# Layer-0 attention: the maxima's products in front of the scores in TensorE's order

## The edit

In each unit of a step TensorE issues the block of maxima first and the block of scores second; before, it was the other way round. No instruction is added or dropped, and the other engines' programs are as they were.

```diff
                     for p in range(PAIRS):
                         for v in range(UNITS):
                             s, pair = score_pair(time, p), max_pair(time, p)
-                            if s is not None:
-                                scores(s, v)
                             if pair is not None:
                                 maxima(m, pair, v)
                                 m += 1
+                            if s is not None:
+                                scores(s, v)
                             if v == 2 and value_group(time, p) is not None:
                                 for kt in range(TT):
                                     values(value_group(time, p), kt)
```

## The computation

```python
x = L0_attn_x                                    # (8, 512, 128)
x = x + _L0_attn_ref(_layernorm(x), W_DKV, W_UK, W_UV, W_UQ, W_O)
x = x + _L0_ffn_ref(_layernorm(x), ...)
x = x + _L1_attn_ref(_layernorm(x), ...)
x = x + _L1_ffn_ref(_layernorm(x), ...)

def _L0_attn_ref(x, W_DKV, W_UK, W_UV, W_UQ, W_O):
    c_kv = x @ W_DKV
    k, v = heads(c_kv @ W_UK), heads(c_kv @ W_UV)
    q = heads(x @ W_UQ)
    scores = einsum('bqhd,bkhd->bhqk', q, k) / sqrt(8)
    probs = softmax(where(causal, scores, -inf), axis=-1)
    return einsum('bhqk,bkhd->bqhd', probs, v).reshape(b, t, d) @ W_O
```

## The kernel as it stood

| | |
|---|---|
| time, median of 3 runs (lowest to highest) | 1660.5 us (1654.52 to 1661.58) |
| the profiled execution: its time, its span | 1665.24 us, 1663.5 us |
| mean granted TensorE clock of that execution | 0.896 |
| busy: PE, DVE, ACT, POOL | 1309.4, 899.7, 785.1, 841.8 us |
| from 60 to 420 us (layer-0 attention), each 60 us: PE busy | 52.97 to 55.12 us |
| the same stretches: DVE, ACT, POOL busy | 38.29 to 45.16, 39.14 to 45.00, 19.91 to 33.53 us |

### One profiled run, no edit

How to read it: one execution, slowest core, us unless ns; L and a number is a source line. 1 busy time by engine, 2 the same in 40 slices (tenths; PEclk the granted TensorE clock), 3 DMA queues, 4 the chain that set the end, 5 groups by cost and what they waited for, 6 DMA issues and landing times. The chain is left out here.

```text
span 1663.5 us, 24888 instructions
## 1 busy us (share of the span) xinstructions
PE 1309.4 (79%) x8240; PEld 594.5 (36%) x8240; DVE 899.7 (54%) x1553; ACT 785.1 (47%) x1567; POOL 841.8 (51%) x1019
## 2 busy tenths in 40 slices
PE   3789999998658914999999999999998740079892
PEld 1344444444347801222222222222222240068882
DVE  3667777676112237777767777777765051022223
ACT  1466766667323421666555656566555210033340
POOL 4233544454434411676757676767565406734441
PEclk9999999999669955999999999999999955589996
DMA  4333333231047541322212222222211104147776
GB/s 108 62 98 94 89 87 97 65 84 34 14 137 201 159 124 35 67 59 54 65 47 59 54 65 47 66 48 66 47 28 28 40 1 129 50 115 205 194 197 169
DMA packets 144573, 140.87 MB, mean 85 GB/s; under 512 B 24112, under 2 KB 118768, under 8 KB 141392
## 3 DMA queue, kind: packets, MB, share of 16 engines
q1 hardware_dynamic: 129440, 120.89, 29.3%
q0 software_dynamic: 7104, 14.66, 2.6%
q10 hardware_dynamic: 7920, 3.93, 0.9%
HBM read 98.17 MB, written 40.47 MB: 83 GB/s over the span
## 5 line engine op out<-in xcount | busy, mean ns | idle before, releaser
L1118 POOL TENSOR_TENSOR A_prob_sums<-A_probs 128x1024 f32<-128x1024 f32 x128 | 301.9, 2358 | 193.8 <-ACT A_probs L1283 172.3
L1174 DVE TENSOR_REDUCE A_neg_max<-A_work 128x2 f32<-128x1024 f32 x256 | 311.9, 1221 | 123.0 <-PE A_work L1391 121.7
L1283 ACT ACTIVATE A_probs<-A_scores 128x512 f32<-128x512 f32 x512 | 277.7, 596 | 189.9 <-PE A_scores L1380 186.0
L1405 PE MATMUL A_o<-A_probs,A_v 128*64 128x512 f32 x1024 | 276.6, 619 | 2.4 <-ACT A_ctxT L1292 2.4
L1929 ACT ACTIVATE F_hT<-F_hp,F_w 128x256 f32<-128x256 f32 x252 | 105.2, 470 | 272.1 <-PE F_hp L1897 270.7
L644 ACT ACTIVATE A_probs<-A_scores 128x512 f32<-128x512 f32 (+1 forms) x384 | 179.8, 522 | 81.8 <-PE A_scores L731 80.8
L1992 POOL DMA_INDIRECT results<-F_ys,F_xs x126 | 121.3, 963 | 172.6 <-DVE F_ys L1952 149.4
L1886 PE MATMUL F_tp<-identf,F_xs 128*128 128x128 f32 x126 | 26.5, 296 | 140.9 <-DMA F_xs<-x_slots 140.9
L1391 PE MATMUL A_work<-k_stack,q_stack 48*128 48x512 bf16 x512 | 105.2, 391 | 34.1 <-DMA k_stack<-qk_scratch 28.8
L1897 PE MATMUL F_hp<-F_xsT,F_w 128*128 128x256 f32 x504 | 124.8, 392 | 0.2
L550 DVE TENSOR_REDUCE A_neg_max<-A_work 128x8 f32<-128x1024 f32 x64 | 78.3, 1224 | 86.1 <-PE A_work L749 86.1
(11 more groups left out here) (243 smaller groups left out, 2013.2 us busy)
## 6 DMA issues: line engine op xcount, KB each, us to landing
A_recip<-A_recips SPq DMA_DIRECT2D x64, 256.0 KB, 4.0
F_w<-in_L_ffn_w SPq DMA_DIRECT2D x63, 258.0 KB
F_w<-in_L_ffn_w SPq DMA_DIRECT2D x63, 256.0 KB
qk_scratch<-A_qk_parts SPq DMA_DIRECT2D x64, 192.0 KB, 3.1
k_stack<-qk_scratch SPq DMA_DIRECT2D x192, 64.0 KB
x_slots<-zero SPq DMA_DIRECT2D x16, 520.0 KB, 3.6
F_xs<-x_slots SPq DMA_DIRECT2D x63, 130.0 KB
q_stack<-qk_scratch SPq DMA_DIRECT2D x32, 192.0 KB
```

Of the source, the lines that this page charges most:

```text
L1118: pool.tensor_tensor(PS[:, s % 3, c], PT[:, n % RING], PT[:, n % RING + 1], ALU.add)\
L1174: dve.tensor_reduce(M[:, g % 2, v, 2 * i:2 * i + 2], WORK[:, m % 2], AX.X, ALU.max, negate=True).then_inc(w_free, 1)
L1283: act.activation(PT[:, n % RING, half, :], S[:, half, :], ACT.Exp, scale=scale).then_inc(exp_done, 1)
L1405: i = pe.matmul(O[DV * half:DV * half + DV, :], V[:, kt, at:at + DV], PT[:, n % RING, half, :], start=(kt == 0), stop=(kt == TT - 1))
```

## Measured

New time over old: 1.0222, so slower.

The changed kernel takes 1695.22 us (median of four runs, 1689.74 to 1700.99) against 1660.61 us before (median of four): ratio 1.0222, 95% interval 1.0181 to 1.0263, slower by some 35 us. The profiled execution took 1690.74 us, span 1689.0 us; its mean granted clock is 0.888 (0.896 before).

A forecast was written before the change was run, and what follows sets the result against it. TensorE's fixed order, with the loop from scores to exponents and back, was taken to bound the kernel; 11 us from three steps of eight in seven rounds, plus a few, made some 14 us: 1675 us, range 1660 to 1692 us.

The forecast's parts named there:

- the first maxima leave the stretch in which ScalarE works through the exponents: From first to last scores, some 2.7 us paced by ScalarE: the first maxima (0.93 us) move out, in front of the scores.
- The sum: Steps paced by ScalarE: 3 x 7 x 0.54 = 11 us, plus a few microseconds from the remaining steps: some 14 us.
- As more waiting in front of scores: Where ScalarE sets the pace, the step grows by 0.54 us, which appears as longer waits of TensorE ahead of scores.
- the third maxima, moved into the stretch, give back 0.39 us: Between first and last scores: the third maxima (0.39 us) move in, set against the 0.93 us that move out.
- the net figure of 0.54 us a step: Growth of each step paced by ScalarE: 0.93 us of first maxima less 0.39 us of third maxima.
- the way to the other side: Where TensorE sets the pace, maxima in front fill waits for exponents; a fifth of 46.8 us regained gives about 1651 us.
- the two waits that the prediction counted here: ScalarE waiting 1.04 and 1.96 us for scores mid-step because small jobs fill TensorE; there the exchange was to cost little.

## Afterwards

### Why the prediction was wrong

The kernel became slower, as forecast, but by 34.6 us (1660.61 to 1695.22 us) where 14 were forecast, and 1695 us lies above the range of 1660 to 1692 us. The main cause of the measured outcome is the first block of maxima in front of the first scores, and it costs twice over: directly by making ScalarE wait, some 12 to 15 us, and through TensorE's clock, which falls to 1.2 GHz more often (100 us of layer-0 attention instead of 57 us), some 19 to 22 us.

- That the first maxima leave the stretch in which ScalarE works through the exponents, so that they run while ScalarE is idle: right. With only that block in front of its scores the kernel took 1703.84 us, the whole cost and more; with only the other two in front, 1672.91 us.
- The sum, 11 us from three steps of eight and a few more from the others, 14 us: right in size for the order alone. With both orders' waits filled with products that nobody reads, the kernels took 1667.44 and 1652.13 us, 15.3 us apart, and a round of eight steps wholly at full clock took 48.09 us against 46.43 us, 1.66 us more, or 12.4 us in 7.5 rounds. Its make-up was luck in part: five steps of eight grew, not three, by 2.2 us together, and two gave 0.56 us back.
- **The step that failed: the sum ended there, with waiting as the only cost.** "As more waiting in front of scores" was taken as the end of the chain, and the clock had no term. The longer waits were followed by more time at half clock: 100 us of layer-0 attention instead of 57 us, and those 57 us stood in the trace of the kernel before. In the step p = 5 of a round, just before one fall (196.44 to 200.20 us) TensorE was busy 2.54 of 3.76 us; from 200.20 to 207.00 us the granted clock was 0.50. Filling the waits of the steps p = 5 to 7 with products that nobody reads brought 1695.22 us down to 1680.28 us, and filling one more place (p = 3), where VectorE is waited for, to 1667.44 us. At full clock these products changed nothing: the same round took 47.31 us without them and 47.29 us with them. Taking the difference of the two orders' filled kernels for the order's share, 34.6 - 15.3 = 19 us, over half of the cost, go with the clock; taking the 12.4 us of the rounds at full clock, 22 us.
- That the third maxima, moved into the stretch, give back 0.39 us: wrong in the step that shows it, though the net figure of 0.54 us a step was met there, which is luck. In the step p = 5 the transposes that follow wait for ScalarE's copy and start 2.79 to 2.80 us after the first exponents in either order, so those maxima were hidden before as well. The step grew from 3.95 to 4.50 us, and did so too without the third maxima's move; so the 0.93 us of the first maxima must have replaced some 0.4 us of other waiting, which no line shows by itself.
- That maxima in front fill waits where TensorE sets the pace, which was the way to the other side: this happens, but with a net gain in one step of eight. At full clock the step p = 2 went from 7.79 to 7.26 us; five steps grew by 0.24 to 0.55 us. Of the two waits that the prediction counted here, 1.04 and 1.96 us, only the first stands at full clock. The second lies in a step with a mean granted clock of 0.74, and is 0.19 us in the same step at full clock.

On the clock, the Trainium skill, page "TensorE: Matmul & The Clock Gate", section "Part 1: The HAM clock gate", says that the throttled state is the default and that activity releases it. The traces agree: with the same products, and with others that nobody reads in the waits, the steps p = 5 and 6 of a round stay at a granted clock of 1.00 where they read 0.82 and 0.68.

What stays open: with only the second and third blocks in front the kernel took 13 us more than before, and its trace shows only some 2 us of them. The 19 to 22 us of the clock are differences of runs, and the filled kernels of the two orders still spend 39 and 22 us at half clock. Nor do the runs show when exactly the clock falls: one round of the changed kernel, in the same order, ran wholly at full clock.

### What to carry to other kernels

In an in-order engine that trades data with a slower one, put its independent work between the request and the answer, not ahead of the request; whether a block there is free depends on what ends the next wait, so look at that before counting anything as given back. When a change lengthens TensorE's waits, add a term for its clock: compare stretches at granted clock 1.00 to get the cost of the order, and count the half-clock time apart. Where TensorE waits in every round, products that nobody reads can be cheaper than the half clock: three a round in one place made the kernel before 0.5% faster.

### What the runs showed of the hardware

The clock fell without any long standstill. The longest single wait of TensorE between 180 and 207 us of the changed kernel, with two falls in it, was 1.1 us, and in the last 3.76 us ahead of the second fall it was busy for 2.54 us. Ahead of the last round of layer-0 attention a fall lasted some 3 to 10 us, and the step p = 6 took up to 7.92 us in it instead of 5.97 us.
